# Cross attention's scores from operands stacked by transfers, router activations in PSUM, and two pieces of work moved later

**Trace summary.** How to read it: one execution, slowest core, us unless ns; L and a number is a source line. 1 busy time by engine, 2 the same in 40 slices (tenths; PEclk the granted TensorE clock), 3 DMA queues, 4 the chain that set the end, 5 groups by cost and what they waited for, 6 DMA issues and landing times.

```text
span 235.9 us, 7176 instructions
## 1 busy us (share of the span) xinstructions
PE 217.1 (92%) x2927; PEld 179.7 (76%) x2927; DVE 160.7 (68%) x332; ACT 131.6 (56%) x299; POOL 141.8 (60%) x106
## 2 busy tenths in 40 slices
PE   0899999999999999899899997999999999999791
PEld 0757776788888879785468486899999999998681
DVE  1965763776959582778696899896987565564342
ACT  2304785586666764655467474478876443444130
POOL 1789129999798946493310009989799979700000
PEclk9999999999999999999999999999999999999997
DMA  6926930414505231405000005466580000000002
GB/s 196 263 35 224 394 99 4 164 46 153 178 3 181 45 138 28 153 6 179 4 0 3 0 3 181 178 197 235 174 291 1 4 3 3 0 3 4 4 4 94
DMA packets 18168, 22.85 MB, mean 97 GB/s; under 512 B 3450, under 2 KB 15826, under 8 KB 18130
## 3 DMA queue, kind: packets, MB, share of 16 engines
q1 hardware_dynamic: 18130, 22.33, 29.1%
HBM read 21.79 MB, written 0.52 MB: 95 GB/s over the span
## 4 chain that ended last, share of the span: by engine, by line
PE 74%; DVE 13%; POOL 5%; issue 3%; DMA 2%; ACT 2%; DVEq 0%; ACTq 0%; POOLq 0%
PE ps L987 13%; PE ps L970 13%; PE ps L724 7%; PE ps L707 6%; PE ps L805 5%; PE ps L689 4%; PE ps L678 4%; PE ps L654 4%; PE ps L1013 4%; PE ps L928 3%; PE ps L647 2%; PE ps L595 2%; PE ps L626 2%; DMA xs<-in_x_dram 2%; POOL wp L499 2%
## 5 line engine op out<-in xcount | busy, mean ns | idle before, releaser
L499 POOL TENSOR_TENSOR wp<-stage,wp 128x2048 f16<-128x2048 f32 x13 | 53.1, 4084 | 0.9
L493 POOL TENSOR_SCALAR stage<-stage 128x2048 f32<-128x2048 f32 x14 | 28.4, 2027 | 22.6 <-DVE wp L1365 19.8
L1247 ACT ACTIVATE ps<-ps,biasT 128x128 f32<-128x128 f32 x96 | 26.5, 350 | 20.1 <-PE ps L970 20.1
L987 PE MATMUL ps<-wp,hp 128*128 128x256 f16 (+1 forms) x288 | 36.0, 273 | 0.0
L1580 DVE CAST hp<-ps 128x512 f16<-128x512 f32 x24 | 16.5, 687 | 21.6 <-ACT ps L1247 21.6
L987 PEld LDWEIGHTS ps<-wp,hp 128*128 128x128 f16 x288 | 27.0, 98 | 2.7
L1107 ACT ACTIVATE prob<-ps,nmax 128x256 f32<-128x256 f32 x64 | 25.2, 478 | 6.7 <-DVE nmax L1371 6.4
L1371 DVE TENSOR_REDUCE nmax<-ps 128x4 f32<-128x1024 f32 x16 | 19.5, 1222 | 11.3 <-PE ps L654 11.2
L970 PE MATMUL ps<-xg,wp 128*128 128x128 f16 x384 | 22.7, 219 | 0.9 <-DVE hp L1582 0.9
L1093 ACT ACTIVATE wp<-stage 128x2048 f16<-128x2048 f32 x10 | 19.2, 1920 | 6.1 <-DMA stage<-in_L_ffn_w_dram 6.1
L970 PEld LDWEIGHTS ps<-xg,wp 128*128 128x128 f16 x384 | 21.5, 98 | 1.0 <-issue 1.0
(11 more groups left out here) (196 smaller groups left out, 452.4 us busy)
## 6 DMA issues: line engine op xcount, KB each, us to landing
stage<-in_L_ffn_w_dram SPq DMA_DIRECT2D x16, 1024.0 KB, 5.2
ctx_ring<-in_ctx_dram SPq DMA_DIRECT2D x4, 512.0 KB, 5.4
stage<-in_L_ffn_rw_dram SPq DMA_DIRECT2D x1, 1024.0 KB, 7.5
xs<-in_x_dram SPq DMA_DIRECT2D x1, 512.0 KB, 4.3
out_dram<-xn SPq DMA_DIRECT2D x4, 128.0 KB, 2.2
wraw<-in_L_xattn_q_w_dram SPq DMA_DIRECT2D x1, 256.0 KB, 4.5
wraw<-in_L_xattn_k_w_dram SPq DMA_DIRECT2D x1, 256.0 KB, 4.8
wraw<-in_L_xattn_v_w_dram SPq DMA_DIRECT2D x1, 256.0 KB, 5.0
```

The source lines that it names most:

```text
L493: pool.tensor_scalar(w, w, WSCALE, 1.0, ALU.mult, ALU.mult).then_inc(chunk_scaled, 1)
L499: pool.tensor_tensor(lo, stage[:, k % STAGE, :], hi, ALU.subtract).then_inc(split_lo_p, 1)
L987: m = pe.matmul(ps[:, bank, 0:D], hp[:, b % 2, hl, hc, :], weights(expert(b), 2 + wl, hc * D, D), start=(hc == 0 and hl == 1), stop=(hc == ...
L1247: m = act.activation(piece, piece, ACT.Silu, bias=bias, scale=1 / WSCALE)
```

**Starting point.**

- median of 3 runs: 237.64 us (237.25 to 237.96)
- the profiled execution: 238.13 us, span 235.9 us
- TensorE (PE) busy: 217.1 us, 92% of the span
- VectorE (DVE) busy: 160.7 us, 68%
- GpSimd (POOL) busy: 141.8 us, 60%
- ScalarE (ACT) busy: 131.6 us, 56%
- DMA, 47.0 to 83.5 us: share 0.34, 111 GB/s
- DMA, 13.4 to 47.0 us: share 0.45, 155 GB/s

**Computes.**

```python
# cross attention: 16 heads of 16, keys from the context
q, k, v = norm(x) @ q_w.T + q_b, ctx @ k_w.T + k_b, ctx @ v_w.T + v_b   # split in heads
scores = where(mask > 0, -inf, q k^T / sqrt(16)); x += softmax(scores) v
# self attention: 8 heads of 32, low-rank projections per head
t = einsum('bshd,hrd->bshr', xh, V); q|k|v = einsum('bshr,hdr->bshd', t, U) + b
x += softmax(q k^T / sqrt(32)) v
# mixture of experts: 8 experts, top 2, hidden 1024
logits = silu(x @ rw1 + rb1) @ rw2 + rb2; p = softmax(top2(logits))
for e in range(8): out += we[:, e] * (silu(x @ w1[e] + b1[e]) @ w2[e] + b2[e])
```

**Change tried.** The three score terms of a head pair and its mask are put on top of each other: rows 0 to 31 hold low queries and high keys, rows 32 to 63 high queries and low keys, rows 64 to 95 high and high, rows 96 to 127 the mask (-65504 in the queries, 0 or 65504 in the keys). Two products of 128 rows, one for each batch of the tile, then give what seven products of fewer rows gave. Keys and queries are still computed by the same engines, into buffers that are borrowed from other stages (a ring of three groups for keys), and transfers on SyncE's queue copy them, 32 partitions at a time, into the stacks: 12 for each of four key groups, 12 for the queries, 4 for the mask. The loads of context group 3 and of the chunks change places with them. The router's SiLUs write back to PSUM, over four banks, and VectorE reads them there. GpSimd splits chunk 6 at the router's last tile, not before the first. The overflow table lies in PSUM, its steps are the same but for their order and one more, and it is computed behind expert blocks 1 and 3; the engines read the number of extra blocks ahead of block 4.

```diff
+        RING = 3
+        more_keys = onehot[:, :, :, :].rearrange("p a t n -> p (a t n)")
+        k_hi = [xnT[:, :, :].rearrange("p c n -> p (c n)").bitcast(F16).rearrange("p (g c n) -> p g c n", g=2, c=DC)[:, g]
+                for g in range(2)] + [more_keys[:, 0:DC * 2 * SK].rearrange("p (c n) -> p c n", c=DC)]
+        k_lo = (xg[:, :, :, :, :].rearrange("p a l c n -> p (a l c n)").rearrange("p (c n) -> p c n", c=DC),
+                yp[:, :, :, :].rearrange("p a l n -> p (a l n)").rearrange("p (c n) -> p c n", c=DC),
+                keys_left[:, :, :])
+        qbd_hi = x3p[:, :, :, :].rearrange("p l t d -> p (l t d)").rearrange("p (c b h q) -> p c b h q", c=DC, b=B, h=2)
+        qbd_lo = onehotT[:, :, :].rearrange("p a n -> p (a n)").rearrange("p (c b h q) -> p c b h q", c=DC, b=B, h=2)
+        mask16 = h32[:, :, :].rearrange("p a n -> p (a n)").bitcast(F16)
...
+        early_keys = asb("early_keys", [P, 2, PAIRS, 2 * SK], F16)
         v_sb = asb("v_sb", [P, KT, XH, VW])
-        mask_row = asb("mask_row", [P, B * SK], BF16)
-        qbd = asb("qbd", [P, 2, DC, B, 2, SQ], F16)
-        qbd_hi, qbd_lo = qbd[:, 0], qbd[:, 1]
+        queries = asb("queries", [P, PAIRS, B, 2, SQ], F16)
...
+        table = ps[:, 7, P:]
...
+        over = tb(E, 3)
+        extra = tb(1 + E)
+        jump = tb(1 + E)
+        extra_to = tb(E, rows=1)
+        own_slot = tb(NT, E)
+        skip = own_slot
+        gslot = tb(NT, E)
+        slot12 = tb(2, NT, E)
+        slot = tb(2, NT)
+        extra_at = tb(2 * NT, EXTRA)
+        extra_in = tb(NT, EXTRA)
+        owner3 = tb(EXTRA, E, rows=1)
+        owner_f = tb(EXTRA, rows=1)
...
+        def keys_of(t):
+
+            return early_keys[:, t] if t < 2 else late_keys[:, t - 2]
+
+        def router_bank(hc):
+
+            return (0, 1, 2, 4)[hc % 4]
...
-            sp.wait_ge(mask_ready, 1)
-            for i in range(1, 4):
-                sp.dma_start(mask_row[32 * i:32 * i + 1, :], mask_row[0:1, :]).then_inc(mask_spread, 16)
-            for n in range(2, 4):
+
+            def stack_keys(n, quarters=range(4)):
+                sp.wait_ge(k_lo_out, DC * (n + 1))
+                for r in quarters:
+                    rows = slice(32 * r, 32 * (r + 1))
+                    stack = keys_of(n).rearrange("p (c r) k -> p c r k", c=DC)[:, :, r]
+                    for to, part in ((LO_ROWS, k_hi[n % RING]), (HI_ROWS, k_lo[n % RING]), (HI_ROWS_2, k_hi[n % RING])):
+                        sp.dma_start(stack[to], part[rows]).then_inc(in_keys[n], 16)
+
+            def stack_queries(part, to, half):
+                for r in (2 * half, 2 * half + 1):
+                    rows = slice(32 * r, 32 * (r + 1))
+                    stack = queries[:, :, :, :, :].rearrange("p (c r) b h q -> p c r (b h q)", c=DC)[:, :, r]
+                    sp.dma_start(stack[to], part[rows].rearrange("p c b h q -> p c (b h q)")).then_inc(in_queries[half], 16)
+
+            def load_context(n):
                 sp.wait_ge(ct_done, 2 * (n - 1))
                 sp.dma_start(ctx_sb[:, n % 2], ctx_g[:, 4 * n:4 * n + 4]).then_inc(in_ctx[n], 16)
-            for k in range(NCHUNK):
+
+            def load_chunk(k):
                 if k >= STAGE:
                     wait_low_part(sp, k - STAGE)
                 if k == 0:
@@ -397,6 +452,30 @@
                     src = (w1, w2)[(k - 1) % 2][(k - 1) // 2].rearrange("(c p) h -> p c h", p=P)
                 sp.dma_start(stage[:, k % STAGE, :].rearrange("p (c h) -> p c h", c=src.shape[1]),
                              src).then_inc(in_stage[k % STAGE], 16)
+
+            load_context(2)
+            sp.wait_ge(mask_ready, 1)
+            for t in range(NT):
+                sp.dma_start(keys_of(t)[MASK_ROWS], mask16[MASK_ROWS, 2 * t * SK:2 * (t + 1) * SK].unsqueeze(1).broadcast_to(
+                    [32, PAIRS, 2 * SK])).then_inc(in_keys[t], 16)
+            for k in range(STAGE):
+                load_chunk(k)
+            stack_keys(0, (0, 1))
+            load_context(3)
+            stack_keys(0, (2, 3))
+            sp.wait_ge(qbd_ready, 1)
+            stack_queries(qbd_lo, LO_ROWS, 0)
+            sp.wait_ge(qbd_hi_ready, 1)
+            stack_queries(qbd_hi, HI_ROWS, 0)
+            stack_queries(qbd_hi, HI_ROWS_2, 0)
+            stack_keys(1)
+            stack_queries(qbd_lo, LO_ROWS, 1)
+            stack_queries(qbd_hi, HI_ROWS, 1)
+            stack_queries(qbd_hi, HI_ROWS_2, 1)
+            stack_keys(2)
+            stack_keys(3)
+            for k in range(STAGE, NCHUNK):
+                load_chunk(k)
...
+            pool.wait_ge(sc_done, 4)
             high(5)
...
-            split(6)
             for t in range(NT):
                 norm_scale(2, t)
                 pool.wait_ge(xn_ready, xn_count(2, t))
+                if t == TAIL:
+                    split(6)
                 pool.wait_ge(x3p_hi, t + 1)
                 pool.tensor_tensor(x3p[:, 1, t, :], xn[:, t, :], x3p[:, 0, t, :], ALU.subtract).then_inc(x3p_lo, 1)
...
-                if u < 2:
-                    pe.wait_ge(mask_ready, 1)
-                    pe.wait_ge(mask_spread, 48)
-                    pe.wait_ge(qbd_ready, 1)
-                    pe.wait_ge(qbd_hi_ready, 1)
-                    if u == 0:
-                        pe.wait_ge(ct_out_d, 4)
-                        pe.wait_ge(ct_out_a, 4)
-                    else:
-                        pe.wait_ge(k_lo_out, 4 * DC)
+                if u == 0:
+                    pe.wait_ge(in_queries[0], 96)
+                    pe.wait_ge(mask_rows, 1)
+                    pe.wait_ge(ct_out_d, 4)
+                    pe.wait_ge(ct_out_a, 4)
+                elif u == 1:
+                    pe.wait_ge(in_queries[1], 96)
+                    pe.wait_ge(k_lo_out, 4 * DC)
                 else:
                     pe.wait_ge(exp_ready, 2 * (u - 2) + 2)
-                pe.wait_ge(k_lo_out, DC * (t + 1))
-                rows = [slice(32 * (2 * pp + i), 32 * (2 * pp + i + 1)) for i in range(2)]
+                pe.wait_ge(in_keys[t], 208)
                 for i in range(2):
-                    one = slice(rows[i].start, rows[i].start + 1)
-                    pe.matmul(ps[:, 2 * (u % 2) + i, :], ones_bf[one, :], mask_row[one, 2 * t * SK:2 * (t + 1) * SK],
-                              start=True, stop=False, skip_group_check=True)
-                for j in range(2):
-                    b = 2 * t + j
-                    keys = slice(b * SK, (b + 1) * SK)
-                    for lhs, rhs in ((qbd_lo, kT_hi), (qbd_hi, kT_lo), (qbd_hi, kT_hi)):
-                        for i in range(2):
-                            m = pe.matmul(ps[:, 2 * (u % 2) + i, j * SK:(j + 1) * SK], lhs[rows[i], c, b, :, :],
-                                          rhs[rows[i], c, keys], start=False, stop=(j == 1 and rhs is kT_hi and lhs is qbd_hi),
-                                          skip_group_check=True)
+                    pair = 4 * c + 2 * pp + i
+                    for j in range(2):
+                        m = pe.matmul(ps[:, 2 * (u % 2) + i, j * SK:(j + 1) * SK], queries[:, pair, 2 * t + j, :, :],
+                                      keys_of(t)[:, pair, j * SK:(j + 1) * SK], start=True, stop=True)
                 m.then_inc(sc_done, 1)
...
-                if hc >= 3:
-                    pe.wait_ge(r1_act, hc - 2)
-                router_products(ps[:, hc % 3, early], hc, early).then_inc(r1_done, 1)
+                if hc >= 4:
+                    pe.wait_ge(r1_lo, hc - 3)
+                router_products(ps[:, router_bank(hc), early], hc, early).then_inc(r1_done, 1)
...
             def router_silu(hc):
                 act.wait_ge(r1_done, hc + 1)
-                if hc >= 2:
-                    act.wait_ge(r1_lo, hc - 1)
-                act.activation(r32[:, hc % 2, :], ps[:, hc % 3, 0:TAIL * P], ACT.Silu,
+                piece = ps[:, router_bank(hc), 0:TAIL * P]
+                act.activation(piece, piece, ACT.Silu,
                                bias=biasT[:, RB + hc:RB + hc + 1], scale=1 / WSCALE).then_inc(r1_act, 1)
 
...
+            def owners():
+
+                dve.memset(extra[:, 0:1], 0.0)
+                link(dve.tensor_reduce(extra[:, 1:], over[:, :, :], AX.X, ALU.add))
+                link(dve.tensor_tensor_scan(jump[:, :], minus_one[:, :], extra[:, :], float(E), ALU.add, ALU.add))
+                link(dve.tensor_tensor(extra_to[:, :], jump[0:1, 1:], behind[0:1, :], ALU.subtract))
+                link(dve.tensor_tensor(owner3[:, :, :], extra_to[0:1, :].unsqueeze(1).broadcast_to([1, EXTRA, E]),
+                                       iota_f[0:1, 0:EXTRA].unsqueeze(2).broadcast_to([1, EXTRA, E]), ALU.is_le))
+                link(dve.tensor_reduce(owner_f[:, :], owner3[:, :, :], AX.X, ALU.add))
+                dve.tensor_copy(owner[:, EXTRA:], extra_to[0:1, E - 1:E])
+                dve.tensor_scalar(owner[:, 0:EXTRA], owner_f[:, :], float(E - 1), None, ALU.min).then_inc(owner_ready, 1)
```

(123 more changed lines are left out.)

22 lines of the change are left out of this document (4 added, 18 removed).

**Predicted.** TensorE was taken to set the cross attention's pace, with GpSimd limiting the gain. From 237.6 us: -3 (cross attention), -1.3 (routing), +0.7 (queue) = 234.0 us, range 231.0 to 237.3.

**Effect.** New time over old: 1.0818, so slower.

The changed kernel took 257.84 us (median of 4 runs, 254.56 to 258.96) against 237.75 us before: 8.2% slower, ratio 1.0818 (95% interval 1.0752 to 1.0885). The profiled execution took 258.14 us with a span of 256.1 us, 20.2 us more than before.

The account below looks back on a forecast made before the run.

Parts of the forecast that it names:

- The price of the queue: SyncE's queue: about 61 more transfers, 0.5 to 0.6 us each, some 30 us of issuing; context group 3 waits, +0.7 us.
- the case against it: Cross attention: second query stack and chunk 3 late, TensorE then GpSimd stand 5 us, about 239 us; slower 0.12.
- A unit: Cross attention, two head pairs on TensorE: from 3.04 to about 2.5 us; fourteen units offer about 7 us.
- shared the gain with GpSimd: Cross attention: GpSimd's chunk splits and norm scales limit the gain to about 3 us; term -3 us.
- Behind the router: Routing: without the overflow table on VectorE, some 1.3 of 3.3 us come back; term -1.3 us.
- SiLUs in PSUM: Router's stage, full of products: they change nothing that can be priced; no term.

**Why the prediction was wrong.**

The forecast was 234.0 us, faster; the kernel took 257.84 us against 237.75, slower by 20.1 us.

**The main cause is SyncE's queue.** It issues one transfer after another, and nearly each of the 60 that stack keys and queries takes 0.60 us on it, 0.64 us from one to the next. All the stacks, context group 3 and the weight chunks pass through it in program order, and it is busy almost without a break from 20.6 us to past 73 us. The first stack went out at 28.6 us and chunk 3, behind the last, at 73.1 us. TensorE stood 9.3 us for the context, and GpSimd 3.1 us for chunk 3, which before had been there. (The context's load was issued late, at 36.3 us, and also took 9.0 us to land, with the DMA engines full.)

Three results show the queue at work. With context group 3 issued first, the time stayed (257.2 us): TensorE stood 10.1 us for the stacks in its place. With 40 of the 60 transfers left out, and VectorE's constant moved and the context first in both, the kernel took 241.1 us instead of 249.7. And with those 40 issued, but cut to 32 bytes a piece, the waits were at nearly the same places as with all their bytes (first scores at 42.9 and 43.6 us, chunk 3's split at 74.8 and 74.6), though the DMA engines were only 16% busy at 36 to 40 us, just before those scores. The time of that kernel can't be used for this: it was 266.8 us, with TensorE at half clock from 80 to 120 us, which is not explained.

The Trainium skill (DMA: Bandwidth & Descriptors, "Rules for kernel authors") advises to coalesce many small transfers into one large one. The trace agrees as far as the issuing goes: 64 KB, 128 KB and 2 KB transfers of 32 partitions all took 0.60 us to issue; fewer and larger ones were not tried. The same page of the Trainium skill ("Issuing engines are not separate DMA queues") calls the time to initiate a transfer on its sequencer usually small beside the transfer itself. A single one was so here (0.60 us, against 2.1 us from issue to landing for the late key stacks), but the transfers overlapped and their issues did not, and it was the sum of the issues that the readers waited for.

**A second cause was not seen at all: a constant on VectorE.** The mask rows of the queries (32 partitions, 8192 columns) were filled by VectorE before its first norm, 6.88 us, and the first norm began at 9.49 us instead of 5.10. The diff showed the line, and the prediction has no term for it. It is worth 7.8 us: with the constant copied by ScalarE the kernel took 250.0 us. 4.3 us of this are the late start, and 2.3 us more came back in the cross attention, where the stretch at the lower clock was shorter; the rest isn't assigned. In the order in which they were tried, the constant gave 7.8 us, the context's place 0.3 (no more than noise), the 40 transfers 8.6, and 3.6 us were left above the kernel before.

**The price of the queue was the step that failed.** The prediction counted the 61 more transfers rightly, took their issue a little low (0.5 to 0.6 us each, some 30 us; its own row of three in 1.80 us gives 37), and named the right readers: context group 3, the second query stack, chunk 3. But it gave the whole only 0.7 us in the sum, and 5 us (239 us) in the case against it. It put that issue beside the work, as if it could run ahead. But no stack can go out before the keys that it copies, and from the first one, at 28.6 us, the queue issued almost without a break for 44.5 us. A count from the rows before would have done: at 0.60 us a piece, 60 pieces are 36 us, and begin no earlier than the first keys, at about 23 us; so chunk 3, last in the line, could not be issued before 59 us, when GpSimd wanted it landed already (59.2 us), and a chunk took 5.2 us (median) from issue to landing. The first keys and chunk 3's split in the kernel before:

```profile
21.94 0.75 DVE L1382 SCALAR_TENSOR_TENSOR kT_lo<-ps,biasT,kT_hi 128x512 f16<-128x512 f32 x1 [0.54 <-ACT kT_hi L1121]
...
59.24 1.90 POOL L487 TENSOR_SCALAR wp<-stage 128x2048 f16<-128x2048 f32 x1
```

The prediction also left out that an issue can take longer: the four mask transfers took 4.1 us, and the first key transfer, right behind the three chunks of 1 MB, 3.38 us.

**Idle time cost the clock as well,** which the prediction has not. In the changed kernel TensorE's clock fell to the lower of its two levels between 37 and 41 us, while it stood, and was still there in the next transposes, which took 1.97 us instead of about 1.0, and again from 84 to 92 us, where one unit took 4.5 us and the next 3.8 instead of 2.46. That is at least some 4 us (0.9 + 2.0 + 1.3). It follows the standing; no run shows it by itself.

**The gains were right, and sized well.** A unit fell from 3.04 to 2.46 us, forecast 2.5. The stages shared the gain with GpSimd, as forecast, but it can't be read apart from the losses: the slip goes from 19.1 us at chunk 3's split to 18.3 us at the end of the cross attention, with 3.3 us lost to the clock between. Behind the router the one-hot matrices to the second block's products took 10.8 us before and 8.95 us after, 1.9 us less, forecast 1.3; but 1.2 us were lost just ahead, in products that ran at the lower clock after the logits (4.0 us from the logits to the first one-hot, before 2.8). SiLUs in PSUM changed nothing: the router's products run as before, though VectorE's casts of 384 columns from PSUM take 0.55 us, from SBUF 0.36.

**What stays open.** With 40 transfers left out and the constant moved, the kernel was still 1.6% above the one before (241.05 against 237.45 us), with 6.2 us of TensorE standing for the first stacks while the DMA engines were full of chunks; that loading the chunks later would give these back was not tried. Why the time with 40 short transfers rose to 266.8 us, 40 us at half clock in a TensorE that the page shows busy, is not explained. And of the 20.2 us of the profiled execution 2.1 lie behind the last store's issue (4.0 us to the end, 1.9 before).

**What to carry to other kernels.**

Count the transfers that a change puts on one queue, multiply by the issue time that the trace shows for one (0.60 us in the kernel before, 0.64 us from one to the next after), add it up in program order from the first operand's ready time, and compare with the moment each reader wants its data, the last in the line above all. When TensorE's saving of 0.58 us per unit (some 9 us in all) is paid with 60 transfers of 0.64 us (38 us), it must have 38 us of a free queue to pay from. Count also what must wait at the head of the line: with 40 of the 60 gone, the first stacks were still late behind 3 MB of chunks. And look in a diff for constants written ahead of an engine's first useful work: they delay everything once.

**What the runs showed of the hardware that was not expected.**

- A transfer between SBUF buffers of 32 partitions holds SyncE's queue 0.60 us, whether it moves 2 KB, 64 KB or 128 KB.
- The first one behind three loads of 1 MB took 3.38 us in the changed kernel, and 5.50 us with the context loaded first. Busy DMA engines alone are not the reason: at 37 to 41 us they were as full (share 1.14), and each transfer took about 0.60 us.
- A constant written by VectorE over 32 partitions and 8192 columns of float16 took 6.88 us, 0.84 ns a column; the same copied by ScalarE took 7.01 us and held up less: the first context transposes then began at 11.08 us (11.34 in the kernel before).
- The lower clock can stay for 40 us of products without a gap: 0.53 from 80 to 120 us, with score products of 64 rows. Of 8 runs of the two kernels with such products, 5 had a mean clock of 0.90 or less; of the runs with 128 rows none was below 0.937.
